# Weights stored in DRAM in the order of the SBUF partitions

**Profile.** The page is one execution under the profiler, slowest core; times in us unless marked ns, Lnnn a source line. Parts: engine busy times, 40 slices in busy tenths (PEclk is TensorE's granted clock), DMA queues, the critical chain, the costliest instruction groups (busy, mean ns, idle before and its releaser), DMA issues.

```text
span 100.4 us, 2288 instructions; the slowest of 8 cores (98.4 to 100.4 us)
## 1 busy us (share of the span) xinstructions
PE 81.5 (81%) x866; PEld 68.6 (68%) x866; DVE 76.3 (76%) x185; ACT 63.7 (63%) x111; POOL 55.3 (55%) x68
## 2 busy tenths in 40 slices
PE   0000895899999999999999989694699999999960
PEld 0000592588888779888888867582589887888840
DVE  0459279794989999989969959999989978225541
ACT  5405818989699899997993625721866544866000
POOL 7237202985479795579892898066002840397240
PEclk9999999999999999999999999999999999999999
DMA  1898999999998000000000000000000000000014
GB/s 61 171 299 216 249 310 345 349 326 316 293 325 255 28 0 3 7 0 0 0 0 7 0 10 0 0 7 0 0 3 7 0 0 0 0 0 7 0 64 145
DMA packets 5503, 9.54 MB, mean 95 GB/s; under 512 B 370, under 2 KB 3314, under 8 KB 5492
## 3 DMA queue, kind: packets, MB, share of 16 engines
q1 hardware_dynamic: 5492, 9.40, 30.6%
HBM read 8.87 MB, written 0.52 MB: 94 GB/s over the span
## 4 chain that ended last, share of the span: by engine, by line
PE 66%; DVE 13%; DMA 9%; POOL 4%; issue 3%; SPq 2%; DVEq 0%; POOLq 0%
PE bank L1090 9%; DMA wmod_t<-in_w_mod_a 9%; PE bank L1092 8%; PE bank L1094 8%; PE bank L1253 7%; PE bank L1254 7%; PE bank L1098 4%; PE bank L1133 4%; PE bank L1060 4%; PE bank L1273 3%; PE bank L1271 3%; POOL state L355 2%; PE bank L1220 2%; PE bank L1047 2%; PE bank L1037 2%
## 5 line engine op out<-in xcount | busy, mean ns | idle before, releaser
L1090 PE MATMUL bank<-wa_hi,n_hi 128*128 128x256 f16 x80 | 22.9, 286 | 0.8 <-DVE n_lo L673 0.8
L1092 PE MATMUL bank<-wa_lo,n_hi 128*128 128x256 f16 x80 | 22.8, 285 | 0.0
L1094 PE MATMUL bank<-wa_hi,n_lo 128*128 128x256 f16 x80 | 22.7, 284 | 0.0
L379 POOL TENSOR_TENSOR wa<-n 128x512 f16<-128x512 f32 x7 | 8.5, 1239 | 14.2 <-ACT n L561 14.2
L1060 PE MATMUL bank<-small,n 128*128 128x128 f32 x32 | 6.7, 354 | 11.3 <-ACT n L530 10.5
L1253 PE MATMUL bank<-n_hi,w 128*128 128x256 f16 x64 | 14.2, 273 | 0.7 <-DVE n_lo L871 0.7
L338 POOL TENSOR_TENSOR rot<-rot,neg 128x512 f32<-128x512 f32 x10 | 13.4, 1349 | 1.5 <-DVE neg L687 1.4
L1254 PE MATMUL bank<-n_lo,w 128*128 128x256 f16 x64 | 14.2, 273 | 0.0
L1060 PEld LDWEIGHTS bank<-small,n 128*128 128x128 f32 x32 | 4.7, 179 | 12.9 <-issue 10.8
L344 POOL TENSOR_TENSOR n_lo<-o,n_hi 128x512 f16<-128x512 f32 x7 | 9.3, 1322 | 5.7 <-DVE n_hi L670 5.7
L328 POOL TENSOR_TENSOR rstd<-var_s,minus_half 128x4 f32<-128x4 f32 (+1 forms) x5 | 6.1, 1210 | 10.6 <-DVE var_s L665 10.4
(11 more groups left out here) (124 smaller groups left out, 203.8 us busy)
## 6 DMA issues: line engine op xcount, KB each, us to landing
x_sb<-in_x SPq DMA_DIRECT2D x8, 256.0 KB, 9.4
wf<-in_w_up SPq DMA_DIRECT2D x1, 1024.0 KB, 11.9
wf<-in_w_gate SPq DMA_DIRECT2D x1, 1024.0 KB, 14.8
wmod<-in_w_mod_b SPq DMA_DIRECT2D x1, 1024.0 KB, 17.6
wf<-in_w_down SPq DMA_DIRECT2D x1, 1024.0 KB, 19.0
wa<-in_w_vqg SPq DMA_DIRECT2D x1, 768.0 KB, 11.3
wmod_t<-in_w_mod_a SPq DMA_DIRECT2D x1, 512.0 KB, 8.9
wa<-in_w_k SPq DMA_DIRECT2D x1, 256.0 KB, 5.2
```

The lines of the kernel that those rows point to most:

```text
L379: nc.gpsimd.tensor_tensor(hid_lo[:, i, 2 * p:2 * p + 2], hid[:, p], hid_hi[:, i, 2 * p:2 * p + 2], ALU.subtract)\
L1090: nc.tensor.matmul(dst[:, s], n1_hi[:, g, c, toks], wa_hi[:, c, cols], start=s == 0 and c == 0, stop=False, skip_group_check=True)
L1092: nc.tensor.matmul(dst[:, s], n1_hi[:, g, c, toks], wa_lo[:, c, cols], start=False, stop=False, skip_group_check=True)
L1094: nc.tensor.matmul(dst[:, s], n1_lo[:, g, c, toks], wa_hi[:, c, cols], start=False, stop=False, skip_group_check=True)
```

**Timings so far.**

| what | value |
|---|---|
| time, median of 3 runs | 101.42 us (101.38 to 102.0) |
| span of the profiled execution, slowest core (core 5) | 100.4 us |
| spans of the eight cores | 98.4 to 100.4 us |
| PE / DVE / ACT / POOL busy | 81% / 76% / 63% / 55% |
| packets of the load queue | 5492, 9.40 MB |
| packets under 2 KB, under 8 KB | 3314, 5492 |

**Computes.**

```python
mod = (_silu(c) @ wmod).reshape(2, 6, 1, -1)
sa, ca, ga, sb, cb, gb = (mod[:, n] for n in range(6))
ga, gb = ((2 * (g >= 0) - 1) * jnp.maximum(jnp.abs(g), 0.25) for g in (ga, gb))
h = layernorm(x) * (1 + ca) + sa
q, k, v = (heads(h @ W.T + b) for W, b in ((Wq, bq), (Wk, bk), (Wv, bv)))
g = sigmoid(heads(h @ Wg.T + bg))
q, k = elu(rope(q)) + 1, elu(rope(k)) + 1
# per chunk of 64 tokens: S += k^T v, Z += sum of k; out = g * (q S) / (q Z + 1e-6)
x = x + ga * (out @ Wo.T + bo)
h = layernorm(x) * (1 + cb) + sb
wu, wg, wd = ternary(W_up), ternary(W_gate), ternary(W_down)
x = x + gb * ((silu(h @ wu.T) * (h @ wg.T)) @ wd.T)
```

**Modification.** The host arranges every weight matrix as 128 rows, row p holding all that goes to partition p. The loads read it so. Places of the data in SBUF, the order of the loads, their sizes and every operation of the engines are the same. `w_k` and `w_vqg` still go to two separate pieces in each partition of SBUF.

```diff
-            chunked = lambda w: w.rearrange("(c p) n -> p c n", p=P)
...
-            sp.dma_start(wa32[:, :, K], chunked(w_k)).then_inc(s_wk, 16)
-            sp.dma_start(wmod_t[:], chunked(w_mod_a)).then_inc(s_wmod_a, 16)
+            sp.dma_start(wa32[:, :, K], w_k.rearrange("p (c n) -> p c n", c=DC)).then_inc(s_wk, 16)
+            sp.dma_start(wmod_t[:].rearrange("p c n -> p (c n)"), w_mod_a).then_inc(s_wmod_a, 16)
             load_x(ORDER[4])
             load_x(ORDER[3])
-            sp.dma_start(wa32[:, :, D:4 * D], chunked(w_vqg)).then_inc(s_wvqg, 16)
+            sp.dma_start(wa32[:, :, D:4 * D], w_vqg.rearrange("p (c n) -> p c n", c=DC)).then_inc(s_wvqg, 16)
...
-            sp.dma_start(wf32[:, 0].rearrange("p (c e) -> p c e", c=DC), chunked(w_up)).then_inc(s_wf[0], 16)
+            sp.dma_start(wf32[:, 0], w_up).then_inc(s_wf[0], 16)
...
-            sp.dma_start(wf32[:, 2].rearrange("p (e d) -> p e d", e=EC), w_down.rearrange("(e p) d -> p e d", p=P)).then_inc(s_wf[2], 16)
-            sp.dma_start(wo32[:], chunked(w_out)).then_inc(s_wo, 16)
+            sp.dma_start(wf32[:, 2], w_down).then_inc(s_wf[2], 16)
+            sp.dma_start(wo32[:].rearrange("p c n -> p (c n)"), w_out).then_inc(s_wo, 16)
...
+    rows = lambda w: w.reshape(-1, P, w.shape[1]).transpose(1, 0, 2).reshape(P, -1)
...
-        "w_mod_a": a["wmod"][:, :2 * D].T,
+        "w_mod_a": rows(a["wmod"][:, :2 * D].T),
...
-        "w_k": a["attn_Wk"].T,
+        "w_k": rows(a["attn_Wk"].T),
...
```

More of the change, by code:

```diff
@@ L282, in _ @@
             sp.dma_start(small[:], small_t).then_inc(s_small, 16)
-            sp.dma_start(wa32[:, :, K], chunked(w_k)).then_inc(s_wk, 16)
-            sp.dma_start(wmod_t[:], chunked(w_mod_a)).then_inc(s_wmod_a, 16)
+            sp.dma_start(wa32[:, :, K], w_k.rearrange("p (c n) -> p c n", c=DC)).then_inc(s_wk, 16)
+            sp.dma_start(wmod_t[:].rearrange("p c n -> p (c n)"), w_mod_a).then_inc(s_wmod_a, 16)
             load_x(ORDER[4])
             load_x(ORDER[3])
-            sp.dma_start(wa32[:, :, D:4 * D], chunked(w_vqg)).then_inc(s_wvqg, 16)
+            sp.dma_start(wa32[:, :, D:4 * D], w_vqg.rearrange("p (c n) -> p c n", c=DC)).then_inc(s_wvqg, 16)
             load_x(ORDER[5])
             sp.dma_start(rope[:], rope_t).then_inc(s_rope, 16)
-            sp.dma_start(wf32[:, 0].rearrange("p (c e) -> p c e", c=DC), chunked(w_up)).then_inc(s_wf[0], 16)
+            sp.dma_start(wf32[:, 0], w_up).then_inc(s_wf[0], 16)
             load_x(ORDER[7])
             load_x(ORDER[6])
-            sp.dma_start(wf32[:, 1].rearrange("p (c e) -> p c e", c=DC), chunked(w_gate)).then_inc(s_wf[1], 16)
-            sp.dma_start(wmod[:], chunked(w_mod_b)).then_inc(s_wmod_b, 16)
-            sp.dma_start(mask[:], mask_t).then_inc(s_mask, 16)
-            sp.dma_start(wf32[:, 2].rearrange("p (e d) -> p e d", e=EC), w_down.rearrange("(e p) d -> p e d", p=P)).then_inc(s_wf[2], 16)
-            sp.dma_start(wo32[:], chunked(w_out)).then_inc(s_wo, 16)
+            sp.dma_start(wf32[:, 1], w_gate).then_inc(s_wf[1], 16)
+            sp.dma_start(wmod[:].rearrange("p c n -> p (c n)"), w_mod_b).then_inc(s_wmod_b, 16)
+            sp.dma_start(mask[:].rearrange("p c n -> p (c n)"), mask_t).then_inc(s_mask, 16)
+            sp.dma_start(wf32[:, 2], w_down).then_inc(s_wf[2], 16)
+            sp.dma_start(wo32[:].rearrange("p c n -> p (c n)"), w_out).then_inc(s_wo, 16)
             sp.dma_start(bo_rows[:], b_out.broadcast_to([P, D])).then_inc(s_wo, 16)
@@ L1361 @@
     attn = "kvqg"
+    rows = lambda w: w.reshape(-1, P, w.shape[1]).transpose(1, 0, 2).reshape(P, -1)
     shared = {
-        "w_mod_a": a["wmod"][:, :2 * D].T,
-        "w_mod_b": a["wmod"][:, 2 * D:],
-        "w_k": a["attn_Wk"].T,
-        "w_vqg": np.concatenate([a[f"attn_W{n}"].T for n in attn[1:]], 1),
+        "w_mod_a": rows(a["wmod"][:, :2 * D].T),
+        "w_mod_b": rows(a["wmod"][:, 2 * D:]),
+        "w_k": rows(a["attn_Wk"].T),
+        "w_vqg": rows(np.concatenate([a[f"attn_W{n}"].T for n in attn[1:]], 1)),
         "b_attn": np.concatenate([a[f"attn_b{n}"] for n in attn])[None],
-        "w_out": a["attn_Wo"].T,
+        "w_out": rows(a["attn_Wo"].T),
         "b_out": a["attn_bo"][None],
-        "w_up": a["ffn_W_up"].T,
-        "w_gate": a["ffn_W_gate"].T,
-        "w_down": a["ffn_W_down"].T,
-        "mask_t": mask,
+        "w_up": rows(a["ffn_W_up"].T),
+        "w_gate": rows(a["ffn_W_gate"].T),
+        "w_down": rows(a["ffn_W_down"].T),
+        "mask_t": mask.reshape(P, -1),
     }
@@ L1377 @@
         b, first = core // PER_BATCH, OWN * (core % PER_BATCH)
-        rows = np.concatenate([a["attn_x"][b, :first], np.zeros((T - OWN - first, D), np.float32), a["attn_x"][b, first:first + OWN]])
+        tokens = np.concatenate([a["attn_x"][b, :first], np.zeros((T - OWN - first, D), np.float32), a["attn_x"][b, first:first + OWN]])
         valid = np.zeros((P, TILES * PG), np.float32)
@@ L1383 @@
         arrays = {
-            "x": rows.reshape(GROUPS, TILES, P, D).transpose(0, 2, 1, 3).reshape(GROUPS, P, TILES * D),
+            "x": tokens.reshape(GROUPS, TILES, P, D).transpose(0, 2, 1, 3).reshape(GROUPS, P, TILES * D),
             "small_t": np.concatenate([a["c"][b].reshape(DC, P).T, np.broadcast_to(a["c"][b], (P, D)), valid, ident], 1),
```

**Forecast.** One early load, `wmod_t`, was taken to set the end through the chain up to the first projection, then mostly TensorE. 101.42 - 0.8 = 100.6 us, with 99.4 to 101.8 us expected to hold it 8 times in 10.

**Outcome.** New time over old: 0.9885, so faster.

The changed kernel takes 100.09 us (median of 4 runs, 100.03 to 100.46), the kernel before 101.59 us (median of 4, 101.38 to 102.0). The ratio is 0.9885 with a 95% interval of 0.9844 to 0.9926: 1.2% faster, about 1.2 us by the ratio, while the two medians lie 1.5 us apart.

What follows compares the result with a forecast made beforehand.

Steps and rivals of the forecast that it cites:

- What the change is worth is what it brings forward in this load: First 18 us: the chain waits on the 8.93 us `wmod_t` load; feed-forward weights only arrive earlier for engines not waiting.
- The long runs move at the rate of larger pieces, 336 instead of 263 GB/s, which saves 0.9 us: `wmod_t` load: the 1.10 MB of the first stretch at 336 GB/s would take 3.3 us, 0.9 us less than 4.20 us.
- Of 0.9 us about 0.8 arrive, as TensorE and VectorE shift together: From `wmod_t` to the end: about 0.8 of 0.9 us counts; token groups landing behind `wmod_t` must come earlier too.
- Later loads or the key weights may come late, or the wait may move to the token groups: Before first projection: tokens or key weights 1 us later, 102.4 us (slower by over 1%: 0.10); or wait moves, 101.4 us.

**Why the prediction was partly right.**

**The forecast:** 100.6 us, 0.8 us less, from one early load (`wmod_t`, the first part of `wmod`), in a range of 99.4 to 101.8 us. Measured were 100.09 us, 1.5 us below the median of the kernel before, and a ratio of 0.9885 (0.9844 to 0.9926), about 1.2 us.

**The main cause**, shown: `wmod_t` landed earlier (8.3 to 6.9 us after its issue, medians of the cores), and all behind it up to the end moved by 1.0 to 1.1 us in the medians of the cores. With `wmod_t` alone changed the ratio was 0.985 (0.974 to 0.996); with it alone put back it landed at 8.15 us again and the median span was 99.1 us. And what made it late was that the four pieces of a partition lay 128 KB apart in DRAM: with the old rows kept, still in runs of 1 KB, but 132 KB apart, it landed at 7.45 us and the median span was 98.05 us. These last two ran on different chips; against the kernel before on the same chip, over all executions, the first was 0.2 us shorter in the median span of its cores (99.3 to 99.1 us) and the second 0.95 us (99.15 to 98.2 us).

**"What the change is worth is what it brings forward in this load"** held. With this load alone in the new layout, and every other weight as before, the ratio was already 0.985, and the changed kernel with this load alone put back lost the gain again.

**"The long runs move at the rate of larger pieces, 336 instead of 263 GB/s, which saves 0.9 us"** was the step that failed, in its reason. The rate did rise in the window from 9.0 to 13.2 us, on core 5 from 263 to 302 GB/s, but that was not the source: by 1.78 MB, the data up to the end of this load, the queue was no earlier than before (10.1 against 10.0 us). With the 1 KB packets kept on the SBUF side and the data in one run in DRAM, `wmod_t` still landed at 7.4 us; with separate 1 KB runs close together, at 7.45 us. I had taken an order of completion for a rate: a load is done when its last packet is, and before the change its last packets ended 2.2 us after enough bytes for it had moved.

The size of that step was 0.9 us; measured at the landing were 1.4 us from the kernel before to the changed one, and 0.9 us (8.4 to 7.5 us) with this load alone laid out by partition on the first chip of the experiments. That 0.9 us stands there too is luck, as the rate it was worked out from is not the cause. The forecast as a whole came near because the path was right, and not this term.

The Trainium skill, page "DMA: Bandwidth & Descriptors", section "Specifications", puts the smallest transfer for full rate at 512 B; by that rule, pieces of 1 and of 4 KB should not differ, and the two runs with 1 KB pieces agree. The same page of the Trainium skill, section "Latency and other measured facts", reports for copies between DRAM tensors that large powers of two as row pitch lower the rate and that 4 KiB of padding restored it, with an inferred cause in the memory channels. The copies in this row of the Trainium skill ran at 103 GB/s with a pitch of 4 MiB (214 when padded) and still at 207 GB/s with 512 KiB. The 132 KB run agrees with it in kind only (0.7 us of landing for 4 KB of padding): here the distance was smaller, it lay between the pieces of one partition, the load went into SBUF, and the rate of the queue did not fall. No run here shows the channels themselves.

**"Of 0.9 us about 0.8 arrive, as TensorE and VectorE shift together"** held in kind: 1.3 us at VectorE's start became 1.0 us at the first projection. The rest went because VectorE nearly stops waiting for this load (0.3 us left of 1.25 us, medians of the cores), and on five of the eight cores TensorE's own turning of tokens and its idle products then stand right ahead of the projection. From there to the last matmul nothing more was lost in the medians (1.0 us). On the slowest core of the kernel before the gain was larger, 2.2 us of span with 1.0 us of it up to the first projection. There the first projections had run at half pace, a matmul of 256 columns every 0.21 us and not every 0.11 us, until 23.5 us, and after the change they did not. The prediction has no term for this. How much of the gap between 1.1 us (median core) and 1.5 us (median time) it makes is open: with TensorE's idle gap filled in the kernel before the half pace was gone on nearly all cores and the ratio was 0.9988 (0.993 to 1.0045).

**"Later loads or the key weights may come late, or the wait may move to the token groups"** did not happen: on the slowest core the statistics follow the multiplications without idle time, and the wait for the key weights was 0.4 to 1.3 us over the eight cores, where it had been 0.2 to 1.4 us.

**Left open:** the other layouts of `wmod_t` landed at 7.4 to 7.5 us on the two chips of the experiments, the changed kernel at 6.9 us in its own trace. Whether those 0.5 us belong to the chip or to something in the change was not tried. That the distance matters was shown for 128 against 132 KB, not for other distances, and why 128 KB delays some packets is not shown.

**What to carry to other kernels.**

A load is as late as its last packet: compare the landing with the time at which the queue had moved enough bytes for it, and where the two differ, look at addresses before packet sizes. Pieces of one partition that lay 128 KB apart could be laid side by side, or simply be padded (4 KB did it), and this was worth about 1% where the first wait of the kernel hung on one such load. Of all the loads that changed here only the one that is waited for paid, so change it alone first. And look at the slowest core by itself: a late load can also leave an engine idle just before its long run of work.

**What the runs showed of the hardware.**

- Packets of 1 KB cost hardly more than larger ones here: the queue's packets took 30.7 us of the engines' time in 5492 packets and 30.0 us in 3700.
- With the pieces of one partition 128 KB apart, the last packets of a 512 KB load ended 1.85 to 2.2 us after the queue had moved enough bytes for it; with 132 KB 0.85 us.
- TensorE's matmuls of 256 columns came every 0.21 us until 23.5 us on one core of the kernel before, and every 0.11 us after, while the granted clock was given as 1.00 in the whole stretch; right before it were idle gaps of 0.77 and 0.76 us. Other cores had gaps of 0.9 and 1.0 us and full pace behind them, so such a gap alone does not decide it. Filling one gap took the long matmuls away on most cores, but gained nothing that could be measured.
- In its trace the changed kernel's slowest core is set by something else. This core (98.7 us, 1.0 us above the median of the cores) has these windows; behind the stretch and its length stand the busy us of PE, PEld, DVE, ACT and POOL, then the granted clock, here 0.94 and 0.91, the DMA share and GB/s:

```profile
60.00:70.00 10.00, 7.63 (x128) 6.20 (x130) 9.52 (x22) 4.88 (x10) 3.56 (x7) 0.94 0.01 2
70.00:82.00 12.00, 12.00 (x102) 10.12 (x98) 10.09 (x26) 6.69 (x12) 3.94 (x4) 0.91 0.01 2
```
